# Attention and expert kernel: rotation tables from angles, weights over two queues, each engine waiting for its own inputs

## The diff under test

The tables no longer start from one sine and one cosine that are doubled seven times. A ramp 0..128 from GpSimd is multiplied by the angle, whole turns are taken off, and ScalarE takes the sine of all 129 angles at once, for sine and cosine. The two inputs of this are loaded first; four large weights stay on the sync engine's queue, the small ones are issued by ScalarE. The sync engine primes the counters, and the single "setup done" signal is replaced by signals for each input.

```diff
@@ sync engine
-                for dst, src in WEIGHTS:
-                    sp.dma_start(dst, src, ...).then_inc(s_load, 16)
-                for h in range(HPT):
-                    sp.dma_start(mn[h * HD:(h + 1) * HD, :], ...).then_inc(s_load, 16)
+                sp.dma_start(rdec[:, 0:1], decay_log...).then_inc(s_first, 16)
+                sp.dma_start(rdec[:, 1:2], theta...).then_inc(s_first, 16)
                 rows(xin[:, :, :], 0, 0, x_loaded)
-                sp.wait_ge(s_ready, 1)
+                for dst, src in WEIGHTS[0:LARGE]:
+                    sp.dma_start(dst, src, ...).then_inc(s_load, 16)
+                for h in range(HPT // 2):
+                    sp.dma_start(mn[h * HD:(h + 1) * HD, :], ...).then_inc(s_load, 16)
+                for signal in signals:
+                    signal.prime(sp)
+                for r in (ra, rb, rc):
+                    for w in r.freed:
+                        sp.sem_inc(r.freed[w], r.count[w])
@@ GpSimd
+                const(pool.iota(router.ramp[:, 0:AN], pattern=[[1, AN]], base=0, channel_multiplier=0))
+                const(pool.tensor_copy(lead, router.ramp[:, 0:AN]))
+                pool.sem_inc(s_ramp, 1)
@@ ScalarE
+                for dst, src in WEIGHTS[LARGE:]:
+                    act.dma_start(dst, src, ...).then_inc(s_load, 16)
+                for h in range(HPT // 2, HPT):
+                    act.dma_start(mn[h * HD:(h + 1) * HD, :], ...).then_inc(s_load, 16)
+                act.wait_ge(s_first, 32)
+                A(rdec[:, 0:1], rdec[:, 0:1], ACT.Exp).then_inc(s_decay, 1)
+                act.wait_ge(s_decay, 1)
+                A(rdec[:, 0:1], rdec[:, 0:1], ACT.Exp, scale=-1.0).then_inc(s_decay, 1)
+                act.wait_ge(s_angle, 1)
+                A(sinT[:, :], angle[:, 0:P], ACT.Sin).then_inc(s_sine, 1)
+                A(pw[:, 0, 1:2], angle[:, P:AN], ACT.Sin).then_inc(s_sine, 1)
+                act.wait_ge(s_angle, 2)
+                A(cosT[:, :], mirror[:, 0:P], ACT.Sin).then_inc(s_sine, 1)
+                A(pw[:, 0, 0:1], mirror[:, P:AN], ACT.Sin).then_inc(s_sine, 1)
                 act.wait_ge(s_load, NLOAD * 16)
-                act.wait_ge(s_prep, 1)
-                ...
                 A(rs[:, 0:D], rs[:, 0:D], ACT.Sigmoid).then_inc(s_prep, 1)
-                act.wait_ge(s_ready, 1)
+                act.wait_ge(s_scaled, 1)
@@ VectorE
-                dve.wait_ge(s_load, NLOAD * 16)
-                dve.wait_ge(s_const, 7)
+                dve.wait_ge(s_first, 32)
+                ...
+                dve.wait_ge(s_ramp, 1)
+                V.tensor_scalar(angle, lead, whole, None, ALU.mult)
+                V.tensor_tensor(part, theta, whole, ALU.subtract)
+                link(V.tensor_scalar(turns, lead, turn, 12582912.0, ALU.mult, ALU.add))
+                link(V.tensor_scalar(turns, turns, -12582912.0, None, ALU.add))
+                link(V.scalar_tensor_tensor(angle, turns, -6.28125, angle, ALU.mult, ALU.add))
+                link(V.scalar_tensor_tensor(angle, turns, -(TWO_PI - 6.28125), angle, ALU.mult, ALU.add))
+                link(V.scalar_tensor_tensor(angle, lead, part, angle, ALU.mult, ALU.add))
+                ...
+                dve.wait_ge(s_const, 9)
+                link(V.memset(decay0[:, :], 1.0))
+                dve.wait_ge(s_decay, 2)
+                link(V.tensor_scalar(decay0[:, :], decay0[:, :], rdec[:, 0:1], None, ALU.mult))
+                ...
+                dve.wait_ge(s_load, NLOAD * 16)
                 for e in range(2):
                     V.tensor_scalar(p20W[:, e, :], p20W[:, e, :], vn[:, e:e + 1], None, ALU.mult)
                     ...
-                dve.wait_ge(s_prep, 6)
+                dve.wait_ge(s_prep, 1)
                 for e in range(2):
                     link(V.tensor_tensor(p20W[:, e, :]..., rs[:, 0:D]..., ALU.mult))
-                ...
-                n = 1
-                while n < P:
-                    link(V.tensor_scalar(pw[:, 2, :], pw[:, 0, :], pw[:, 0, 1:2], None, ALU.mult))
-                    ...
-                    n *= 2
-                for signal in signals:
-                    signal.prime(dve)
-                for r in (ra, rb, rc):
-                    for w in r.freed:
-                        dve.sem_inc(r.freed[w], r.count[w])
-                dve.sem_inc(s_ready, 1)
+                dve.wait_ge(s_sine, 4)
+                dve.sem_inc(s_scaled, 1)
@@ TensorE
+                    if u == 0:
+                        pe.wait_ge(s_router, 1)            # ahead of unit 0's router product
-                pe.wait_ge(s_ready, 1)
-                pe.wait_ge(s_router, 1)
+                pe.wait_ge(s_load, NLOAD * 16)
+                pe.wait_ge(s_const, 9)
```

More of the change, by code:

```diff
@@ L423, in prime @@
                 eng.sem_inc(self.sem, self.ahead * self.per)
-        s_load, s_const, s_prep, s_ready = sem("weights_loaded"), sem("constants"), sem("prepared"), sem("setup_done")
+        s_load, s_const, s_prep = sem("weights_loaded"), sem("constants"), sem("prepared")
+        s_first, s_decay, s_angle, s_sine = sem("decay_and_theta_loaded"), sem("decay_exped"), sem("angles_ready"), sem("sines_ready")
+        s_ramp, s_scaled = sem("ramp_ready"), sem("weights_scaled")
         passed = sem("wait_passed")
@@ L510, in attention @@
             (vn[:, :], vnorm.rearrange("(p e) -> p e", e=2)),
-            (rdec[:, 0:1], decay_log.rearrange("(p o) -> p o", o=1)),
-            (rdec[:, 1:2], theta.rearrange("(p o) -> p o", o=1)),
             (gateb[:, :], ctrl_b[GW:].partition_broadcast(P)),
@@ L515, in attention @@
             (rs[:, 0:D], ramp.partition_broadcast(P)))
+        LARGE = 4
         NLOAD = len(WEIGHTS) + HPT
+        AN = P + 1
+        turns, angle, lead, mirror = (cv[:, i, 0:AN] for i in range(4))
         tab = lambda t: t[:, :].unsqueeze(1).broadcast_to([P, BPU, P])
@@ L521, in _ @@
             def _(sp):
-                for dst, src in WEIGHTS:
-                    sp.dma_start(dst, src, allow_slow_non_contiguous=True).then_inc(s_load, 16)
-                for h in range(HPT):
-                    sp.dma_start(mn[h * HD:(h + 1) * HD, :], mnorm.rearrange("(p o) -> p o", o=1)).then_inc(s_load, 16)
                 def rows(dst, grp, s, sig):
@@ L558, in c_ @@
                     yield
+                sp.dma_start(rdec[:, 0:1], decay_log.rearrange("(p o) -> p o", o=1), allow_slow_non_contiguous=True).then_inc(s_first, 16)
+                sp.dma_start(rdec[:, 1:2], theta.rearrange("(p o) -> p o", o=1), allow_slow_non_contiguous=True).then_inc(s_first, 16)
                 rows(xin[:, :, :], 0, 0, x_loaded)
-                sp.wait_ge(s_ready, 1)
+                for dst, src in WEIGHTS[0:LARGE]:
+                    sp.dma_start(dst, src, allow_slow_non_contiguous=True).then_inc(s_load, 16)
+                for h in range(HPT // 2):
+                    sp.dma_start(mn[h * HD:(h + 1) * HD, :], mnorm.rearrange("(p o) -> p o", o=1)).then_inc(s_load, 16)
+                for signal in signals:
[3 more added lines that the diff above has]
+                        sp.sem_inc(r.freed[w], r.count[w])
                 program(sp, ORDERS["sp"], a_, b_, c_)
@@ L600, in _ @@
                 A = nc.scalar.activation
-                act.wait_ge(s_load, NLOAD * 16)
-                act.wait_ge(s_prep, 1)
[L603 to L607, removed]
+                for dst, src in WEIGHTS[LARGE:]:
+                    act.dma_start(dst, src, allow_slow_non_contiguous=True).then_inc(s_load, 16)
+                for h in range(HPT // 2, HPT):
+                    act.dma_start(mn[h * HD:(h + 1) * HD, :], mnorm.rearrange("(p o) -> p o", o=1)).then_inc(s_load, 16)
+                act.wait_ge(s_first, 32)
[8 more added lines that the diff above has]
+                A(pw[:, 0, 0:1], mirror[:, P:AN], ACT.Sin).then_inc(s_sine, 1)
+                act.wait_ge(s_load, NLOAD * 16)
                 A(rs[:, 0:D], rs[:, 0:D], ACT.Sigmoid).then_inc(s_prep, 1)
-                act.wait_ge(s_ready, 1)
+                act.wait_ge(s_scaled, 1)
                 sa, sc = Steps(act, sem("A_act_steps"), ACT_STEPS["A"]), Steps(act, sem("C_act_steps"), ACT_STEPS["C"])
@@ L809, in link @@
                     dve.wait_ge(setup_steps, setup[0])
-                dve.wait_ge(s_load, NLOAD * 16)
-                dve.wait_ge(s_const, 7)
[L813 to L820, removed]
+                dve.wait_ge(s_first, 32)
+                theta, whole, part, turn = rdec[:, 1:2], rdec[:, 2:3], rdec[:, 3:4], pw[:, 1, 0:1]
@@ new lines, in _ @@
+                link(V.tensor_scalar(whole, theta, 1.0 / TWO_PI, 12582912.0, ALU.mult, ALU.add))
+                link(V.tensor_scalar(whole, whole, -12582912.0, None, ALU.add))
+                link(V.scalar_tensor_tensor(theta, whole, -6.28125, theta, ALU.mult, ALU.add))
+                link(V.scalar_tensor_tensor(theta, whole, -(TWO_PI - 6.28125), theta, ALU.mult, ALU.add))
```

(36 more changed lines are left out.)

## The computation

```python
def _p20_scan(x, decay_log, theta):
    xc = x.reshape(b, s, d // 2, 2)
    u = jax.lax.complex(xc[..., 0], xc[..., 1])
    a = jnp.exp(-jnp.exp(decay_log)) * jnp.exp(1j * theta)
    def step(carry, u_t):
        st = carry * a + u_t
        return (st, st)
    ...
normed_p20 = _rmsnorm(p20_read, vnorm_scale)
p20_q, p20_k, p20_v = jnp.split(normed_p20 @ p20c_W, 3, axis=-1)
ramp = jax.nn.sigmoid(ramp_logit)
...
queries = (q_in + ramp * p20_q).reshape(b, s, H, HD)
...
x = _layernorm(x + attention(x, ...))
x = _layernorm(x + experts(x, ...))       # capacity, top 2 of 8
```

## The kernel as it stood

| | us |
|---|---|
| median of three runs | 5414.15 (5396.99 to 5434.59) |
| profiled execution, its own time | 5402.8 |
| its span | 5401.0 |
| TensorE matmuls busy | 4756.3 (88%) |
| VectorE busy | 3415.9 (63%) |
| ScalarE busy | 2068.2 (38%) |
| GpSimd busy | 1396.0 (26%) |
| mean granted TensorE clock | 0.919 |

### One profiled run, no edit

The page is one execution under the profiler, slowest core; times in us unless marked ns, Lnnn a source line. Parts: engine busy times, 40 slices in busy tenths (PEclk is TensorE's granted clock), DMA queues, the critical chain, the costliest instruction groups (busy, mean ns, idle before and its releaser), DMA issues. The chain is left out here.

```text
span 5401.0 us, 213816 instructions
## 1 busy us (share of the span) xinstructions
PE 4756.3 (88%) x95610; PEld 3365.3 (62%) x95610; DVE 3415.9 (63%) x8105; ACT 2068.2 (38%) x3542; POOL 1396.0 (26%) x1813
## 2 busy tenths in 40 slices
PE   5898998898898898899889887499999999999990
PEld 2555555555555555555555555388888888888880
DVE  6777777767777777777777775244444444444447
ACT  3444444444453454444444343032222222223223
POOL 0011121111111112112111111345454545455540
PEclk9898999999998999999899887599999999999995
DMA  1010010010010010001001000122222222222226
GB/s 33 12 32 20 24 32 20 24 31 20 24 31 20 22 30 24 20 24 32 20 23 32 20 24 23 57 37 59 36 56 51 43 53 39 56 53 42 35 39 253
DMA packets 175112, 205.96 MB, mean 38 GB/s; under 512 B 49809, under 2 KB 159458, under 8 KB 170082
## 3 DMA queue, kind: packets, MB, share of 16 engines
q0 software_dynamic: 67808, 68.78, 8.1%
q1 hardware_dynamic: 104194, 108.11, 6.3%
q10 hardware_dynamic: 2304, 16.78, 0.8%
HBM read 106.00 MB, written 85.48 MB: 35 GB/s over the span
## 5 line engine op out<-in xcount | busy, mean ns | idle before, releaser
L1782 PE MATMUL bank<-w2s,hidden_T 128*128 128x256 f32 x4096 | 894.5, 379 | 0.0
L1782 PEld LDWEIGHTS bank<-w2s,hidden_T 128*128 128x128 f32 x4096 | 780.4, 191 | 103.7
L1513 POOL DMA_INDIRECT sum_rows<-result_rows,block_token x256 | 403.1, 1575 | 618.3 <-DVE result_rows L1633 532.3
L1117 PE MATMUL bank<-xT_and_z_out,ctrlW 128*128 128x512 f32 x768 | 452.6, 721 | 2.6 <-issue 2.6
L259 POOL TENSOR_TENSOR router_exp<-router_sorted 128x32 f32<-128x32 f32 x32 | 7.6, 239 | 1671.5 <-DVE router_sorted L234 1671.5
L1628 DVE TENSOR_TENSOR result_rows<-bank,b2s 128x512 f32<-128x512 f32 x128 | 88.5, 692 | 536.3 <-PE bank L1782 536.3
L1661 ACT ACTIVATE product_one<-bank 128x512 f32<-128x512 f32 x128 | 76.5, 597 | 875.3 <-PE bank L1731 875.3
L1731 PE MATMUL bank<-gathered_sums,w_sums 128*128 128x256 f32 x1536 | 375.2, 381 | 8.4 <-DVE product_u L1599 8.4
L1185 PEld LDWEIGHTS bank<-kqi,bd 32*32 32x32 f32 x16384 | 228.7, 117 | 242.7 <-issue 241.8
L1117 PE MATMUL bank<-np,p20W 128*128 128x512 f32 x768 | 373.5, 616 | 4.1 <-DVE conv_out L897 2.3
L1185 PE MATMUL bank<-kqi,bd 32*32 32x48 f32 x16384 | 263.3, 218 | 112.9 <-issue 110.8
(11 more groups left out here) (322 smaller groups left out, 9717.6 us busy)
## 6 DMA issues: line engine op xcount, KB each, us to landing
x<-L_attn_hidden SPq DMA_DIRECT2D x33, 512.0 KB, 3.8
out_squares<-L_attn_hidden SPq DMA_DIRECT2D x32, 512.0 KB, 3.8
x_rows<-x SPq DMA_DIRECT2D x32, 512.0 KB, 3.0
sum_rows<-x SPq DMA_DIRECT2D x32, 512.0 KB, 4.4
sums<-sum_rows SPq DMA_DIRECT2D x16, 1024.0 KB, 6.7
out<-sums ACTq DMA_DIRECT2D x16, 1024.0 KB, 5.6
w1s<-L_ffn_w SPq DMA_DIRECT2D x8, 1024.0 KB, 5.0
w2s<-L_ffn_w SPq DMA_DIRECT2D x8, 1024.0 KB, 7.7
```

The lines of the kernel that those rows point to most:

```text
L1117: ins = T.matmul(ps[:, :], l, r, start=k == 0, stop=k == len(parts) - 1)
L1513: nc.gpsimd.indirect_dma_start(out=acc[:, :], out_offset=bass.IndirectOffsetOnAxis(ap=icur[:, h, j, i:i + 1], axis=0), in_=ysb[:, j, i, :] ...
L1782: ins = nc.tensor.matmul(banks[2 * t][:, i * D:(i + 1) * D], hT[:, j, m, s0:s0 + P], w2s[:, par, m, :], start=m == 0, stop=m == MT - 1)
```

## A guess before measuring

The prediction took the serial VectorE setup ahead of the first work unit to bound the start. Doublings, hidden work, priming and split weight issues save about 27 us: 5414 - 27 = 5387 us, range 5362 to 5408 us.

## Timing with the edit

Run time went down by 0.58%.

The new kernel takes 5386.64 us (median of 15 runs, 5366.72 to 5408.41), the kernel before in the same comparison 5415.52 us (15 runs). The ratio is 0.9942, with a 95% interval of 0.9927 to 0.9956: 0.58% faster, between 24 and 40 us.

The account below looks back on a forecast made before the run.

Parts of the forecast that it names:

- one VectorE line: Setup before the first work unit: scaling, decay pattern, doublings and priming run serially on VectorE; TensorE idle for 46.0 us.
- a first copy at 18 to 22 us: End of the setup: ScalarE's first copy at about 18 to 22 us instead of 47.30.
- a saving of 25 to 29 us: Setup shortened by 25 to 29 us, say 27, reaching the end in full because the units follow serially.
- The doublings: Seven rotation-table doublings on VectorE, 13.9 us, go away; some twenty table instructions of about 0.2 us run during the loads.
- The priming: Priming signals after the doublings, 4.2 us, move from the VectorE line to the sync engine, beside the rest.
- ScalarE's table load: In line before ScalarE's first copy: 1.3 us remains.
- The early start of the table arithmetic, fills and patterns: Table instructions run while weights are in flight, as do memsets and the decay pattern, about 6 us more.
- The weights: Weight issues, 14 us long on one queue, are split over two; weights landed at about 11 to 13 us.
- The scaling with its sigmoid: In line on VectorE after the weights land: about 5 us remains.
- The strongest counter-case: TensorE's granted clock half a point lower costs about 26 us, a full point 52 us: 5435 us; no own chance given.

## Review

### Why the prediction was right

The main cause of the measured 0.58% is that VectorE's serial setup was cut, so that ScalarE's first copy of unit 0 comes at 20.88 us instead of 47.30, and that these 26.4 us reach the end one to one, as far as the intervals tell. The seven doublings of the tables gave 13.9 us of it, the work moved beside the loads 7.1 us, and the priming of the counters 4.1 us; the rest is the weights and the scaling. With the new setup padded to a first copy at 55.39 us, 8.1 us later than before, the kernel took 1.0012 times as long as before (0.9995 to 1.0028), so no gain shows that does not come from the length of the setup (at most some 11 us fit in the interval); with a first copy at 301.61 us it took 1.0450 times as long (1.0428 to 1.0471), where one to one gives 1.0469.

- The prediction said that the setup bounds the start as one VectorE line and that a first copy at 18 to 22 us would follow. Right: 20.88 us. It forecast a saving of 25 to 29 us; the first copies give 26.4 us, the medians 28.9 us with an interval of 24 to 40. That the forecast time of 5387 us met 5386.64 to within 0.4 us is luck: the interval is 16 us wide. So in part is 20.88 us: the terms as written (weights at 11 to 13 us, scaling 5, table load 1.3) add up to 17.3 to 19.3 us, the weights came later than that, and only the wider range of 18 to 22 us took it up.
- The doublings were taken as 13.9 us of the line, all to be gained. Right: with the doublings alone put back, they ran from 20.58 to 34.48 us, and the first copy moved from 20.88 to 35.86 us (0.8 us of it because the weights came later).
- The priming was taken as 4.2 us that cost nothing on the sync engine. Right: with the priming put back on VectorE, ScalarE's table load came 4.6 us after the scaling, instead of 0.1.
- The early start of the table arithmetic, fills and patterns was taken to hide them behind the loads. Right: with both engines made to wait for all weights, VectorE did 9.8 us of that work behind them, and the first copy came at 31.39 us.
- The weights were expected at 11 to 13 us, because the issuing is split over two queues. Wrong in size: they came at 14.7 us, and at 15.4 to 15.6 us in other runs with the same loads, against 15.8 before. The step that failed took the issuing as the limit. It ended at 8.26 us, but the DMA engines were busy until some 12.75 us, and the engines that waited for the weights were released 2 us after that; what fills those 2 us is not shown. With all weights on one queue they came at 17.06 us in one execution, so the split is worth some 1.5 to 2.4 us. As a gain over the kernel before it was only 1.0 us, and 0.2 to 0.4 us by the other traces, so the 26.4 us may be up to 0.8 us too much; the first 512 KB of rows now also go ahead of the weights, whose share in this was not tried.
- The scaling with its sigmoid was put at about 5 us, ScalarE's table load at 1.3 us. They took 4.7 and 1.3 us.
- The strongest counter-case was a granted TensorE clock lower by half a point or a point, priced at 26 and 52 us. (The 5435 us given for a full point is not what the terms make: 5387 + 52 is 5439.) The lower clock is there as scatter: the executions of the new kernel with a granted clock of 0.908 and 0.917 took 5408.41 and 5366.72 us, 46 us a point. The profiled pair had 0.919 before and 0.913 after, and between those two spans 14.5 of the 26.4 us are missing; 0.6 point makes some 28 us by the same price (an estimate), so the clock can account for them, which is argued and not shown. It is no consequence of the shorter setup: the clock lay between 0.908 and 0.917, with a mean of 0.913, in 17 executions of the kernel before (timed beside the padded kernels) and in 15 of the new kernel alike, and over 15 times of each the interval of the difference, 24 to 40 us, holds the 26.4 us and not the 11.9 us of that pair.

### What to carry to other kernels

In a setup that runs once, read the line up to the first instruction of the main loop, and count what stands behind the last load: here 30 us of 46 did, and only the scaling, 5 us of it, needed the weights. Load first what starts a long chain, let each engine wait for its own inputs, and give counter priming to an engine that has time for it. When the gain is near the scatter of single times, the moment of the first loop instruction in one trace tells it to about a microsecond (the weights alone moved by 0.8 us between traces with the same loads), and a pad, its length read from its own trace, shows that it reaches the end.

### What the runs showed of the hardware

Some small instructions took longer when VectorE worked during the loads beside GpSimd. From the timeline of the new kernel:

```profile
4.01 0.44 DVE L835 SCALAR_TENSOR_TENSOR rdec<-rdec 128x1 f32<-128x1 f32 x1
...
13.15 0.20 POOL L211 MEMSET tiles_before<- 128x128 f32 x1
13.41 0.63 POOL L212 MEMSET router_ones<- 128x128 bf16 x1
```

The fill of GpSimd at 13.41 us took 0.63 us in all six kernels whose VectorE starts early. With VectorE and ScalarE held until the weights were there, it took 0.20 us at 12.80 us, while transfers still ran. In the new kernel it begins when the transfers have ended (12.75 us) and ScalarE is idle, beside VectorE's copy of 13.11 to 13.90 us. So it is VectorE's work that goes with the longer fill, not the transfers. The VectorE instruction of 0.44 us took 0.16 us when held; but there GpSimd's work and the loads were both over, so which of the two stretched it is not told apart. In the new kernel this lies beside the loads and costs nothing.

The Trainium skill, "SBUF — State Buffer", section "Who interferes with whom", says that only the port pair shared by these two engines causes contention and that it is an exclusive lock. The fill of 0.63 us fits that, but the fill of 13.15 us, wholly beside the same copy, took no longer than 0.20 us; so the lock itself is not shown here.

Two further costs were not expected. A fill on VectorE begins 0.17 us after the instruction that it waits for (20.61 + 0.48, then 21.27 us, in the kernel with 51 fills added), where most others in the setup follow within 0.05 us, so that a chain of 0.48 us fills advances by 0.66 us. And 45 counter increments on VectorE, the priming with its last signal, took 4.2 us in the kernel before, about 0.09 us each.
